# Attention output with tokens on partitions and row sums as a column of V, then transposed for the projection

## The edit

The row sum becomes a 17th column of each head of V, set to 1.0. P becomes the stationary operand and V the moving one, so O comes out with tokens on partitions, 16 heads of 17 columns. VectorE takes the reciprocal of 16 sums for each token, multiplies into `o_nat`, TensorE transposes `o_nat` in two 128 x 128 blocks, and VectorE copies the transposed blocks to `o_t`. The blocks of ones, and the zeroing of the first group's V, are gone. The diff, cut to its core:

```diff
-        v_diag = sb("v_diag", [P, TILES, PAIRS, BT, 2, D])
-        head_ones = sb("head_ones", [P, 2, D])
-        ones_m = sb("ones_m", [P, 4, D])
-        sum_inv = sb("sum_inv", [P, CK * P])
+        v_diag = sb("v_diag", [P, TILES, PAIRS, BT, 2, D + 1])
+        o_nat = sb("o_nat", [P, HEADS * D])
+        sum_inv = sb("sum_inv", [P, HEADS])
...
+        first_o = [ps_c[b * SEQ:(b + 1) * SEQ, b, 0:HEADS * (D + 1)].rearrange("p (h d) -> p h d", h=HEADS) for b in range(BT)]
+        ps_o = ps_c[:, 0, 0:HEADS * (D + 1)].rearrange("p (h d) -> p h d", h=HEADS)
+        ps_ot = ps_c[:, 1, 0:C].rearrange("p (c q) -> p c q", c=CK)
+        ps_proj = ps_c[:, 1, C:2 * C]
...
 # first_p_times_v (TensorE, group 0)
-                    pe.wait_ge(o_done, n)
-                for hp in range(2):
+                    pe.wait_ge(o_normed, BT * n)
+                for c in range(CK):
                     for r in range(ROWS):
-                        for b in range(BT):
-                            seq = slice(b * SEQ, (b + 1) * SEQ)
-                            pe.matmul(ps_c[row_tile(r), b, P:2 * P],
-                                      ones_m[seq, 2 * hp:2 * hp + 2, :].rearrange("p h d -> p (h d)"),
-                                      first_p[seq, n % 2, r, :, hp, :], start=(hp == 0), stop=(hp == 1))
-                for c in range(CK):
-                    for hp in range(2):
-                        for r in range(ROWS):
+                        for hp in range(2):
                             for b in range(BT):
                                 seq = slice(b * SEQ, (b + 1) * SEQ)
-                                last = pe.matmul(ps_c[row_tile(r), b, c * SEQ:(c + 1) * SEQ],
-                                                 v_m[seq, t, c * ROWS + r, 2 * hp:2 * hp + 2, :]
-                                                 .rearrange("p h d -> p (h d)"),
-                                                 first_p[seq, n % 2, r, c, hp, :], start=(hp == 0), stop=(hp == 1))
+                                j = c * ROWS + r
+                                last = pe.matmul(first_o[b][:, 2 * j + hp, :], first_p[seq, n % 2, r, c, hp, :],
+                                                 v_m[seq, t, j, 3 * hp, :], start=True, stop=True)
                 last.then_inc(pv_done, 1)
+
+            def o_transposed(g, t):
+                n = TILES * g + t
+                pe.wait_ge(o_normed, BT * TILES + n - TILES + 1)
+                if t > 0:
+                    pe.wait_ge(x1_done, n)
+                for c in range(CK):
+                    last = pe.transpose(ps_ot[:, c, :], o_nat[:, c * P:(c + 1) * P], ident[:])
+                last.then_inc(ot_done, 1)
...
 # p_times_v (TensorE, groups 1 to 3)
                 for r in range(ROWS):
                     pe.wait_ge((pt_first, pt_second)[r // 2], a + 1)
                     for c in range(CK):
-                        last = pe.matmul(ps_sum[row_tile(r), c, :], head_ones[:].rearrange("p h d -> p (h d)"),
-                                         p_t[:, r // 2, 2 * (r % 2) + c, :], start=True, stop=True)
-                last.then_inc(sum_done, 1)
-                if t > 0:
-                    pe.wait_ge(x1_done, n)
-                for c in range(CK):
-                    for b in range(BT):
-                        at = slice(b * SEQ, (b + 1) * SEQ)
-                        for r in range(ROWS):
-                            last = pe.matmul(ps_o[row_tile(r), c, at],
-                                             v_diag[:, t, c * ROWS + r, b].rearrange("p h d -> p (h d)"),
-                                             p_t[:, r // 2, 2 * (r % 2) + c, at], start=True, stop=True)
+                        j = c * ROWS + r
+                        for b in range(BT):
+                            at = slice(b * SEQ, (b + 1) * SEQ)
+                            last = pe.matmul(ps_o[at, 2 * j:2 * j + 2, :].rearrange("p h d -> p (h d)"),
+                                             p_t[:, r // 2, 2 * (r % 2) + c, at],
+                                             v_diag[:, t, j, b].rearrange("p h d -> p (h d)"), start=True, stop=True)
                 last.then_inc(pv_done, 1)
...
 # TensorE's order, groups 1 to 3
                     p_times_v(g, t)
                     if b < FJ:
                         mlp_up(m, b)
+                    if t < TILES - 1:
+                        o_transposed(g, t)
                     if t + 2 < TILES:
                         scores(g, t + 2)
...
                     if t == 3:
+                        o_transposed(g, t)
...
 # TensorE's order, group 0
                 first_scores(3)
+                first_o_transposed(0)
                 first_p_times_v(1)
                 projection(0, 0)
                 max_transposed(3)
                 scores_t(3)
+                first_o_transposed(1)
                 first_p_times_v(2)
                 projection(0, 1)
                 k_proj(1, (0,))
                 first_p_times_v(3)
+                first_o_transposed(2)
+                q_proj(1, (0,))
                 projection(0, 2)
-                q_proj(1, (0,))
+                first_o_transposed(3)
+                k_proj(1, (1,))
                 projection(0, 3)
-                k_proj(1, (1,))
...
 # VectorE
-            dve.memset(v_m[:], 0.0).then_inc(zeroed, 1)
-            dve.memset(m_hl[:].bitcast(F32), 0.0).then_inc(zeroed, 1)
-            dve.memset(ones_m[:], 0.0).then_inc(zeroed, 1)
-            dve.memset(head_ones[:], 0.0).then_inc(zeroed, 1)
+            dve.memset(m_hl[:].bitcast(F32), 0.0)
+            dve.memset(v_m[:, :, :, 0:4:3, D:D + 1].rearrange("p t j h d -> p (t j) h d"), 1.0).then_inc(v_ones, 1)
...
 # normalise_o (groups 1 to 3; first_normalise_o does the same in two halves of 64 partitions)
-                inv = sum_inv[:].rearrange("p (c q) -> p c q", c=CK)
-                dve.wait_ge(sum_done, n - TILES + 1)
-                dve.reciprocal(inv, ps_sum).then_inc(sum_inverted, 1)
                 dve.wait_ge(pv_done, n + 1)
-                dve.wait_ge(sum_inverted, n + 1)
-                dve.wait_ge(proj_done, n)
-                dve.tensor_tensor(o_t[:], ps_o, inv, ALU.mult).then_inc(o_done, 1)
+                dve.reciprocal(sum_inv[:], ps_o[:, :, D:D + 1].rearrange("p h d -> p (h d)")).then_inc(sum_inverted, 1)
+                dve.wait_ge(ot_done, n)
+                dve.wait_ge(sum_inverted, BT * TILES + n - TILES + 1)
+                dve.tensor_tensor(o_heads(o_nat[:]), ps_o[:, :, 0:D], sum_inv[:].unsqueeze(2).broadcast_to([P, HEADS, D]),
+                                  ALU.mult).then_inc(o_normed, 1)
+            def o_copy(n, src):
+
+                dve.wait_ge(ot_done, n + 1)
                 if n > 0:
                     dve.wait_ge(proj_done, n)
+                dve.tensor_copy(o_t[:], src).then_inc(o_done, 1)
...
 # VectorE's order, groups 1 to 3
                     normalise_o(g, t)
                     if t > 0:
                         x1_clamp(g, t - 1)
+                    if t < TILES - 1:
+                        o_copy(TILES * g + t, ps_ot)
                     if b < FJ:
                         gate_up(m, b)
+                    if t == TILES - 1:
+                        o_copy(TILES * g + t, ps_ot)
...
 # VectorE's order, group 0
                 first_normalise_o(0)
                 first_scores_max(3)
+                o_copy(0, first_ot[0])
                 first_normalise_o(1)
                 x1_add(0, 0)
+                o_copy(1, first_ot[1])
...
```

More of the change, by code:

```diff
@@ L131, in block_kernel @@
         first_max = s_max[:].rearrange("p i (r j) -> p i r j", r=ROWS)
-        cond_tanh = sum_inv[:, 0:CK * BATCH].rearrange("p (k b) -> p k b", k=CK)
+        cond_tanh = o_nat[:, 0:CK * BATCH].rearrange("p (k b) -> p k b", k=CK)
         table_warm = o_t[:, 0, 0:1]
@@ L148, in block_kernel @@
         h1, h2, g_t = (h1_hi, h1_lo), (h2_hi, h2_lo), (g_hi, g_lo)
[L149 to L153, removed]
+        first_o = [ps_c[b * SEQ:(b + 1) * SEQ, b, 0:HEADS * (D + 1)].rearrange("p (h d) -> p h d", h=HEADS) for b in range(BT)]
+        ps_o = ps_c[:, 0, 0:HEADS * (D + 1)].rearrange("p (h d) -> p h d", h=HEADS)
+        ps_ot = ps_c[:, 1, 0:C].rearrange("p (c q) -> p c q", c=CK)
+        ps_proj = ps_c[:, 1, C:2 * C]
+        first_ot = [bank[:, C:2 * C].rearrange("p (c q) -> p c q", c=CK)
+                    for bank in (ps_m[:, 1], ps_m[:, 1], ps_a[:, 2], ps_a[:, 3])]
+        o_heads = lambda ap: ap.rearrange("p (h d) -> p h d", h=HEADS)
         first_proj = [ps_m[:, 1, 0:C], ps_m[:, 1, 0:C], ps_a[:, 2, 0:C], ps_a[:, 3, 0:C]]
-        max_at = lambda n: ps_c[:, 1, 2 * P:3 * P] if n < 2 else ps_m[:, 0, 0:P]
+        max_at = lambda n: ps_c[:, 1, 3 * P:4 * P] if n < 2 else ps_m[:, 0, 0:P]
         ps_spt = ps_a[:].rearrange("p r (a w k) -> p (r a) w k", a=4, w=2)
@@ L169, in block_kernel @@
         cond_silu, mod_done, heads_ready = sem("cond_silu"), sem("mod_done"), sem("heads_ready")
```

(64 more changed lines are left out.)

## The computation

```python
def _attention(x, attention_mask, qkv_w, proj_w, proj_b):
    ...
    attn = jnp.einsum('bhnd,bhmd->bhnm', q, k) * HEAD_DIM ** (-0.5)
    ...
    p = jax.nn.softmax(attn, axis=-1)
    out = jnp.einsum('bhnm,bhmd->bhnd', p, v).transpose(0, 2, 1, 3).reshape(B, N, C)
    return out @ proj_w.T + proj_b
x = x + _attention(_adaln(x, c, ...), attention_mask, qkv_w, proj_w, proj_b)
x = x + _mlp(_adaln(x, c, ...), mlp_w1, mlp_b1, mlp_w2, mlp_b2)
```

## The kernel as it stood

| | before |
|---|---|
| median of 3 runs | 263.85 us (262.81 to 268.7) |
| profiled execution, its own time / span | 264.57 / 262.8 us |
| TensorE matmul busy (share of the span) | 256.2 us (97%) |
| VectorE busy | 186.6 us (71%) |
| ScalarE busy | 155.0 us (59%) |
| GpSimd busy | 98.4 us (37%) |
| mean granted TensorE clock | 0.994 |

### Its profile

One profiled execution on the slowest core, in us unless ns is written; L12 is line 12 of the kernel. 1 busy time (PEld: TensorE's weight loads), 2 busy tenths in 40 slices (PEclk: granted clock), 3 DMA queues, 4 the chain that ended last, 5 costly groups with the idle time before them and its releaser, 6 DMA issues.

```text
span 262.8 us, 7071 instructions
## 1 busy us (share of the span) xinstructions
PE 256.2 (97%) x2980; PEld 217.3 (83%) x2980; DVE 186.6 (71%) x295; ACT 155.0 (59%) x314; POOL 98.4 (37%) x95
## 2 busy tenths in 40 slices
PE   7999899999999999999999999999999999999996
PEld 7979787887787879897878889897878889988895
DVE  5765877499889867546989786546988776266653
ACT  5637584658679673654588774654586753155440
POOL 1384376607565534124077415024065521130000
PEclk9979999999999999999999999999999999999999
DMA  6953200000200000003000001000000000100002
GB/s 224 364 146 120 84 4 5 2 2 0 82 2 1 2 0 17 28 22 100 2 2 0 2 0 39 4 22 21 4 2 0 2 0 22 60 0 2 0 0 80
DMA packets 6798, 9.69 MB, mean 37 GB/s; under 512 B 1008, under 2 KB 5360, under 8 KB 6768
## 3 DMA queue, kind: packets, MB, share of 16 engines
q1 hardware_dynamic: 6480, 8.70, 10.1%
q10 hardware_dynamic: 288, 0.56, 0.6%
HBM read 7.15 MB, written 2.10 MB: 35 GB/s over the span
## 4 chain that ended last, share of the span: by engine, by line
PE 90%; DVE 4%; ACT 3%; issue 1%; POOL 1%; DVEq 0%; POOLq 0%; ACTq 0%
PE ps_m L316 31%; PE ps_m L619 13%; PE ps_a L316 10%; PE ps_c L316 5%; PE ps_c L566 4%; PE ps_a L529 4%; PE ps_a L511 3%; PE ps_c L543 3%; PE ps_a L619 2%; PE ps_c L619 2%; PE ps_c L324 2%; PE ps_c L552 2%; PE ps_a L431 1%; PE ps_a L373 1%; PE ps_c L491 1%
## 5 line engine op out<-in xcount | busy, mean ns | idle before, releaser
L316 PE MATMUL ps_m<-h_hi,w_hi 128*128 128x512 f32 x116 | 49.7, 428 | 0.0
L316 PE MATMUL ps_m<-h_lo,w_hi 128*128 128x512 f32 x116 | 45.6, 393 | 0.0
L316 PE MATMUL ps_m<-h_hi,w_lo 128*128 128x512 f32 x116 | 45.5, 392 | 0.0
L930 ACT ACTIVATE g_hi<-gate 128x512 fp32r<-128x512 f32 x32 | 20.3, 636 | 36.5 <-DVE gate L1425 36.5
L1058 POOL TENSOR_TENSOR s_sb<-s_sb,s_max 128x1024 f32<-128x1024 f32 x12 | 23.5, 1955 | 28.8 <-DVE s_max L1376 28.8
L1417 DVE SCALAR_TENSOR_TENSOR gate<-ps_m,vec,gate 128x512 f32<-128x512 f32 x28 | 20.9, 747 | 13.0 <-PE ps_m L316 11.7
L1080 POOL TENSOR_TENSOR g_lo<-gate,g_hi 128x512 fp32r<-128x512 f32 x11 | 14.2, 1295 | 39.8 <-ACT g_hi L930 39.8
L619 PE MATMUL ps_m<-w_hi,g_hi 128*128 128x256 f32 x96 | 27.8, 289 | 0.0
L619 PE MATMUL ps_m<-w_lo,g_hi 128*128 128x256 f32 x96 | 27.0, 281 | 0.0
L619 PE MATMUL ps_m<-w_hi,g_lo 128*128 128x256 f32 x96 | 27.0, 281 | 0.0
L316 PEld LDWEIGHTS ps_m<-h_hi,w_hi 128*128 128x128 f32 x116 | 21.8, 188 | 5.7 <-issue 0.6
(11 more groups left out here) (188 smaller groups left out, 622.9 us busy)
## 6 DMA issues: line engine op xcount, KB each, us to landing
out<-y SPq DMA_DIRECT2D x16, 128.0 KB, 1.7
x_in<-x SPq DMA_DIRECT2D x3, 512.0 KB, 3.9
gate<-weights SPq DMA_DIRECT2D x2, 512.0 KB, 6.0
y<-weights SPq DMA_DIRECT2D x2, 512.0 KB, 5.2
w_raw<-weights SPq DMA_DIRECT2D x2, 512.0 KB, 3.8
w_raw<-weights SPq DMA_DIRECT2D x3, 256.0 KB, 5.5
x<-x SPq DMA_DIRECT2D x1, 512.0 KB, 4.1
s_sb<-mod_w ACTq DMA_DIRECT2D x1, 512.0 KB, 4.9
```

Of the source, the lines that this page charges most:

```text
L316: last = pe.matmul(dst, lhs[a][:, k, lhs_at], rhs[b][:, k, rhs_at], start=(k == 0 and (a, b) == PARTS[0]), stop=(k == n - 1 and (a, b) == ...
L930: act.activation(g_hi[:, j, :], gate[:, j % 2, :], ACT.Copy).then_inc(g_hi_done, 1)
```

## Forecast, written ahead of the run

TensorE was taken to bound the kernel: 0.47 - 0.02 - 0.23 = 0.22 us saved a tile, 2.6 us in 12 tiles, nothing in the first group; 263.85 - 2.6 = 261.2 us, 8 times in 10 between 258.0 and 265.2.

## On the chip

New time over old: 1.064, so slower.

| | before | changed |
|---|---|---|
| median | 266.27 us (4 runs, 262.81 to 269.1) | 280.32 us (4 runs, 278.68 to 281.52) |
| profiled execution, its own time / span | 264.57 / 262.8 us | 278.68 / 276.9 us |
| TensorE matmul busy (share) | 256.2 us (97%) | 268.7 us (97%) |
| VectorE busy | 186.6 us | 170.8 us |
| mean granted TensorE clock, profiled execution | 0.994 | 0.975 |

The changed kernel is slower: the ratio is 1.064, 95% interval 1.052 to 1.077.

A forecast was written before the change was run, and what follows sets the result against it.

The forecast's parts named there:

- About 0.45 us a tile for the new P times V: Steady tile, TensorE: same 32 instructions, 34 columns for 64 but two column tiles for four, so again about 0.45 us.
- the sums that go: Steady tile, TensorE: the spread sums, starting 0.47 us ahead of P times V, go, saving 0.47 us a tile.
- The strongest way to the other side: New P times V bound by its weight loads: 0.86 us a tile, 4.9 us more in all, giving 266.1 us.
- A first group that neither gains nor loses: Group 0: about 0.8 us of wait for the first copy against 4 x 0.2 us saved, so nothing.
- A first copy behind the last maximum, with about 0.8 us of wait: Group 0: first copy stands behind the last maximum, ending at 39.88, after the first projection began before; about 0.8 us wait.
- Two transposes for about 0.23 us: Steady tile, TensorE: two transposes come in, about 0.23 us with the changeover, from eight taking 1.03 us.
- The reciprocal off TensorE's path: VectorE: the 1.76 us reciprocal that goes lies off TensorE's path; the room it leaves takes the new copy.
- Products between that cover the longer way to the projection: TensorE, between P times V and the projection: the products between cover the longer way; no cost counted.

## Review

### Why the prediction was wrong

The forecast was 261.2 us, 1% faster; the changed kernel took 280.32 us, 6.4% slower than before (5.2 to 7.7).

The main cause of the measured outcome is the new P times V in group 0. It has P, 64 queries wide, as the stationary operand and 17 columns of V as the moving one. The 64 such instructions of a tile (records, two for each f32 product) take 1.97 us, where P times V and the products with the ones (the sums) took 1.3 together; and TensorE's granted clock fell from 1.0 to 0.5, its lower level of 1.2 GHz, from about 41.4 to 55.0 us. Of the 14.1 us by which the span grew, 11.0 lie in group 0 and 2.1 in the 12 tiles of the other groups. With group 0 alone put back the kernel took 266.7 us, 0.8% over before (264.77 us in the runs beside it); with the same P times V on 51 columns of V in place of 17 the clock stayed up and the kernel took 271.53 us.

- **About 0.45 us a tile for the new P times V.** This step failed. It counted the columns that flow, 34 for 64, and the column tiles side by side, two for four, and took the wider stationary operand, 64 columns for 32, as free. A steady tile (of groups 1 to 3) takes 1.06 us, 33 ns an instruction against 14 before, and so eats the whole gain from the sums that go: 1.06 against 0.59 + 0.45 in the chains of waits. In group 0 tripling the moving columns left P times V at 2.00 us, and halving the stationary ones (half of the output left out) brought it from 1.97 to 1.12.
- The Trainium skill, in "TensorE: Matmul & The Clock Gate", section "LDWEIGHTS (loading the stationary operand)", gives a load of n columns as n / 1.2 ns, so 53 ns for 64; with two column tiles side by side that makes an estimate of 27 ns an instruction. The traces lie a little above this estimate, at 31 ns in group 0 and 33 in the steady tiles.
- **The strongest way to the other side: P times V bound by its weight loads, 266.1 us.** Its mechanism, a pace set by bringing in the stationary operand, fits what the runs showed, and its steady size was close (0.86 us a tile forecast, 1.06 measured). It was applied to the 12 steady tiles only. There it makes 2.3 us over before, and 2.1 were measured, though that is partly luck: P times V cost 0.2 us a tile more, and the sums that go had cost 0.59 and not 0.47.
- **A first group that neither gains nor loses.** This step failed worst. Group 0 has twice the instructions for a tile, 64 on 17 columns each, and was costed by what goes (0.46 us of sums a tile) without a term for P times V itself. It lost 11.0 us: 44.4 for 33.4. The clock is 5.6 us of that, as group 0 took 38.8 us with 51 columns of V, where the clock stayed up. Of the remaining 5.4 P times V has 4 x (2.0 - 1.3) = 2.8 us. The rest, not split further, goes with the new transposes and the later O: TensorE waits 0.9 us for a copy and 1.0 us, where it was 0.2, for the normalised x1.
- **The granted clock as a constant.** The prediction had no term for it. In the 7 us before it fell TensorE was recorded as busy throughout (7.00 of 7.00 us), so its busy share gave no warning. Two of the four executions had a mean clock of 0.951 and took 281.5 us, against 0.975 and 278.68 us of the profiled one, so the clock cost more there; where isn't recorded.
- **A first copy behind the last maximum, with about 0.8 us of wait.** Right in the mechanism: the copy runs at 41.51, right behind the maximum. In the changed kernel the longer P times V covers it (the projection starts at 42.04, as P times V ends); with half the queries in P times V TensorE did wait for it, 1.0 us.
- **Two transposes for about 0.23 us**: held in the steady tiles, with 0.22 us in the chain. In group 0 the two took 0.37 us in the chain at full clock and 0.62 at half.
- **The reciprocal off TensorE's path**: held nearly. VectorE got 15.8 us of work less while the kernel grew by 14; the chain of before passes through a reciprocal of 1.77 us twice, at 47.32 and 86.92 us.
- **Products between that cover the longer way to the projection**: right in the steady tiles, where the projection starts as the scores end; not in group 0, where TensorE waited 0.9 us for a copy.

### What to carry to other kernels

Before two operands of a small f32 matmul are swapped, count the columns of the one that becomes stationary: here 64 columns of P for 32 of V, on two column tiles for four, made the instruction go from 14 to 33 ns though about half as many columns flowed. The kernel before had the 32 columns of V stationary, on four column tiles. The Trainium skill, in "TensorEngine Tiling (Array Packing)", section "When to Use Tiling", has this form for a narrow moving operand: swap the two operands and use column tiling, in two tiles at 64 columns and in four at 32. The runs agree, with 14 ns an instruction that way and 33 the other.

And look at the stretch that the small products stand in. In group 0, where the profiled execution has no product of 512 columns from 34 to 52 us, they cost the clock as well as their own time; the small products of before, which has none of 512 columns from 34 to 44 us, kept theirs. In the steady tiles, between products of 512 columns, P times V of the same kind lost no clock in that execution.

### What the runs showed of the hardware

The granted clock fell while TensorE was recorded as busy: 7.00 of 7.00 us from 34 to 41 us, just before the fall, and 13.63 of the 14.00 us to 55, at 0.51. With the same instructions in group 0 on three times the columns of V, and 1.2 us of idle time in the same 14 us, it stayed at 1.00, and the kernel was 8.8 us quicker for the added work. P times V of a tile in group 0, always 64 instructions, took 2.00 us on 51 moving columns, 1.97 on 17, and 1.12 on 17 with half the stationary columns.

Where instructions take turns on tiles of the array, their starts came closer together: with half the stationary columns 1.12 us for 64 instructions is 17.5 ns, and P times V of before went at 14 ns. The Trainium skill, in "TensorEngine Tiling (Array Packing)", section "Instruction Overhead", gives each matmul an overhead of some 60 cycles, an estimate of 25 ns at 2.4 GHz. The spacing of these records lies under that estimate; counted by f32 products, of two records each, it was 35 and 28 ns.
